# Attention scores from float32r parts in two row halves, with an even stream of maxima

**Profile.** How to read it: one execution, slowest core, us unless ns; L and a number is a source line. 1 busy time by engine, 2 the same in 40 slices (tenths; PEclk the granted TensorE clock), 3 DMA queues, 4 the chain that set the end, 5 groups by cost and what they waited for, 6 DMA issues and landing times.

```text
span 4168.4 us, 77022 instructions
## 1 busy us (share of the span) xinstructions
PE 3465.9 (83%) x18304; PEld 1611.5 (39%) x18304; DVE 2594.4 (62%) x7908; ACT 1982.6 (48%) x4384; POOL 1938.9 (47%) x2503
## 2 busy tenths in 40 slices
PE   8999999945536888888898888888888898888887
PEld 5555555533422333333333333333333333333332
DVE  3444444332125777778777777777777777777775
ACT  2333333311102656565565555656555565556555
POOL 1111111147735656555565655556555565555552
PEclk9999999967667999999999999999999999999999
DMA  3222222246642232221322222222222322222221
GB/s 111 91 91 91 91 91 86 81 147 150 152 101 47 56 82 68 61 73 49 83 50 78 74 59 74 53 80 67 62 67 56 80 52 79 70 60 74 53 73 43
DMA packets 273935, 323.28 MB, mean 78 GB/s; under 512 B 81520, under 2 KB 198000, under 8 KB 273280
## 3 DMA queue, kind: packets, MB, share of 16 engines
q1 hardware_dynamic: 214112, 219.92, 18.8%
q0 software_dynamic: 54816, 81.91, 8.8%
q10 hardware_dynamic: 4608, 16.78, 1.0%
HBM read 115.38 MB, written 83.92 MB: 48 GB/s over the span
## 4 chain that ended last, share of the span: by engine, by line
PE 43%; DVE 10%; issue 9%; ACT 6%; SPq 1%; DVEq 1%; POOL 0%; DMA 0%; ACTq 0%; POOLq 0%
PE ps_o L1350 14%; PE ps_m L1321 11%; PE ps_s L1337 10%; PE ps_x L1296 4%; ACT probs L1126 4%; DVE unmasked L1183 3%; DVE mx L1186 3%; PE ps_x L1364 2%; PE ps_x L1310 1%; DVE mx L1191 1%; DVE s_d L1227 1%; DVE mx L1183 1%; ACT y_d L1100 1%; DVE m_rest L1197 1%; ACT L1126 0%
## 5 line engine op out<-in xcount | busy, mean ns | idle before, releaser
L1126 ACT ACTIVATE probs<-ps_s 128x512 f32<-128x512 f32 (+3 forms) x3072 | 1298.4, 497 | 796.1 <-PE ps_s L1337 787.3
L1183 DVE CUSTOM_DVE_ANT_0 unmasked<-ps_m,later 128x128 bf16<-128x128 f32 (+3 forms) x2048 | 963.9, 486 | 505.2 <-PE ps_m L1321 485.2
L1337 PE MATMUL ps_s<-qs,ks 99*128 99x512 bf16 (+3 forms) x3072 | 871.8, 349 | 171.9 <-ACT probs L1126 118.7
L1321 PE MATMUL ps_m<-ks,qs 96*128 96x512 bf16 (+3 forms) x3072 | 897.1, 338 | 89.0 <-DVE mx L1183 42.5
L1186 DVE TENSOR_REDUCE mx<-ps_m 128x1 f32<-128x512 f32 x1024 | 702.7, 686 | 136.4 <-PE ps_m L1321 133.6
L1000 POOL TENSOR_SCALAR_AFFINE_SELECT probs<-probs 128x512 f32<-128x512 f32 x512 | 332.4, 649 | 933.0 <-ACT probs L1126 932.1
L1350 PE MATMUL ps_o<-probs,v 128*32 128x512 f32 (+3 forms) x6144 | 697.8, 528 | 11.0 <-ACT o_sum L1094 10.6
L1337 PEld LDWEIGHTS ps_s<-qs,ks 99*128 99x128 bf16 x3072 | 288.1, 99 | 755.6 <-ACT probs L1126 496.1
L1321 PEld LDWEIGHTS ps_m<-ks,qs 96*128 96x128 bf16 x3072 | 282.8, 99 | 730.8 <-DVE mx L1183 300.1
L388 PE MATMUL ps_gu<-xnT,w_gu 128*128 128x512 f32 x1024 | 454.0, 599 | 10.6 <-DVE act L314 10.6
L1296 PE MATMUL ps_x<-xT,w_qk 128*128 128x512 f32 x512 | 287.1, 646 | 57.7 <-DMA bias<-in_L_attn_b_proj_dram 41.2
(11 more groups left out here) (109 smaller groups left out, 4057.3 us busy)
## 6 DMA issues: line engine op xcount, KB each, us to landing
qs<-part SPq DMA_DIRECT2D x1280, 32.0 KB, 2.0
ks<-part SPq DMA_DIRECT2D x1280, 32.0 KB, 2.0
x_t<-in_L_attn_x_dram SPq DMA_DIRECT2D x32, 512.0 KB, 4.1
table_dram<-xn SPq DMA_DIRECT2D x32, 512.0 KB, 3.0
xnT_dram<-xnT ACTq DMA_DIRECT2D x32, 512.0 KB, 2.8
y_dram<-y_t POOLq DMA_DIRECT2D x32, 512.0 KB, 3.4
e_w_gu<-fn_expert_gate_up_w_dram SPq DMA_DIRECT2D x64, 256.0 KB, 3.0
xT<-xnT_dram SPq DMA_DIRECT2D x32, 512.0 KB, 4.0
```

The source lines that it names most:

```text
L1126: act.activation(probs[:, u % NPROBS, h, 0:w], ps_s[:, (u * GH + h) % NBUF, 0:w], ACT.Exp, scale=HD ** -0.5).then_inc(p_done, 1)
L1183: dve.tensor_tensor_reduce(unmasked[:, c % NBUF, 0:w], ps_m[:, c % NBUF, 0:w], later[:, HALF - w:HALF], 1.0, LOWEST, ALU.add, ALU.max, mx[ ...
L1321: pe.matmul(ps_m[:, c % NBUF, 0:w], qs[g][0:NT, h, qt * P:(qt + 1) * P], ks[g][0:NT, h, kh * HALF:kh * HALF + w], start=True, stop=True).t ...
L1337: pe.matmul(ps_s[:, (u * GH + h) % NBUF, 0:w], ks[g][0:NT + NPART, h, kt * P:(kt + 1) * P], qs[g][0:NT + NPART, h, q0:q0 + w], start=True, ...
```

**Old kernel.**

- time, median of three runs (lowest to highest): 4171.36 us (4155.34 to 4177.1)
- profiled execution, its own time: 4170.02 us
- its span in the profile: 4168.4 us
- TensorE (PE) busy: 3465.9 us, 83%
- VectorE (DVE) busy: 2594.4 us, 62%
- ScalarE (ACT) busy: 1982.6 us, 48%
- GpSimd (POOL) busy: 1938.9 us, 47%
- granted TensorE clock, mean share of full speed: 0.921

**Reference program.**

```python
xn = layernorm(x)                          # x: 16 sequences x 1024 tokens x 256, float32
# causal attention, 16 heads of 16
Q, K = apply_rope(Q), apply_rope(K)
attn = einsum('bqhd,bkhd->bhqk', Q, K) * scale
attn = softmax(where(causal, attn, NEG_INF), axis=-1)
s = einsum('bhqk,bkhd->bqhd', attn, V).reshape(B, S, dim) @ w_proj + b_proj
g = silu(moe_ffn(xn))                      # 64 experts, top 8, and a shared expert
x = x + s * g
```

**Change tried.** Queries and keys are split into two float32r parts in place of three bf16 parts. Three products of parts are stacked in 48 rows, with two rows for the negated maximum; even heads lie in rows 0 to 63, odd heads in rows 64 to 127. A product of under 256 columns is widened to 256. One chunk of the maxima follows each score product, evenly over the pass, starting 16 chunks ahead. The transposes go: the numerators and the denominators (the latter 16 times over, from columns of ones in the values' tile) are moved by DMA, VectorE takes one reciprocal of 128 x 512 for each half and pair of passes, and GpSimd multiplies. The bias of the projection becomes a product of its own on TensorE, the gate's product is written in place, and the last addition goes to GpSimd. ScalarE makes one cast in place of two for each half of a group.

```diff
-TERMS_Q = (0, 1, 0, 2, 0, 1)
-TERMS_K = (0, 0, 1, 0, 2, 1)
-NT = len(TERMS_Q) * HD
-NPART = 3
+TERMS_Q = (0, 0, 1)
+TERMS_K = (0, 1, 0)
+NTERM = len(TERMS_Q)
+NT = NTERM * HD
+NPART = 2
+SIDE = 64
...
+EARLY = 16
+LAG = 2
 NBUF = 3
 NPROBS = 3
-LAG = 2
-POOL_TERMS = (5,)
+WIDE = 2 * P
...
-        qs = [sb(f"qs{g}", [P, GH, S], BF16) for g in range(NG)]
-        ks = [sb(f"ks{g}", [P, GH, S], BF16) for g in range(NG)]
+        hi = [sb(f"hi{turn}", [P, 2, HALF], F32R) for turn in range(2)]
+        lo = [sb(f"lo{turn}", [P, 2, HALF], F32R) for turn in range(2)]
+
+        qs = [sb(f"qs{g}", [P, 2, S], F32R) for g in range(NG)]
+        ks = [sb(f"ks{g}", [P, 2, S], F32R) for g in range(NG)]
...
+        def chunk(c):
+
+            pair, rest = c // (NCH // 2), c % (NCH // 2)
+            qt, kh = CHUNKS[rest // 2]
+            return pair, rest % 2, qt, kh, min(HALF, (qt + 1) * P - kh * HALF)
...
-                def stack(g, q):
...
+                def stack(g, q, some):
+                    for h, t in some:
+                        r = SIDE * (h % 2) + t * HD
+                        for dst, src, row in ((qs[g], (hi, lo)[TERMS_Q[t]], h * HD),
+                                              (ks[g], (hi, lo)[TERMS_K[t]], GD + h * HD)):
+                            sp.dma_start(dst[r:r + HD, h // 2, :].bitcast(F32),
+                                         src[g % 2][row:row + HD].bitcast(F32).rearrange("p a n -> p (a n)")
+                                         ).then_inc(stacked[g], 16)
...
-                def move_heads(g, q, half):
-
-                    pool.wait_ge(norm_done, q * 2 + (half + 1))
+                def move_heads(b, g, q, half):
+
+                    pool.wait_ge(o_done, q * 2 + (half + 1))
...
                     pool.sem_inc(waited, 1)
-                    for h in range(GH):
-                        r = (g % 2) * GD + h * HD
-                        pool.dma_start(oT[r:r + HD, g // 2, half * HALF:(half + 1) * HALF],
-                                       o_norm[32 * h:32 * h + HD, half]).then_inc(o_in[half], 16)
+                    r = (g % 2) * GD
+                    for dst, lines in ((oT[:, g // 2, half], ((0, 0, 16), (16, 48, 32), (48, 112, 16))),
+                                       (o_den[:, half], ((0, 16, 32), (32, 80, 32)))):
+                        for to, at, n in lines:
+                            pool.dma_start(dst[r + to:r + to + n], o_sum[at:at + n, half]).then_inc(o_in[half], 16)
+
+                def normalise(b, c, half):
+
+                    k = b * 2 + c
+                    pool.wait_ge(den_done[half], k + 1)
+                    pool.sem_inc(waited, 1)
+                    pool.tensor_tensor(oT[:, c, half], oT[:, c, half], o_den[:, half], ALU.mult).then_inc(norm_done[half], 1)
...
-                def normalise(b, g, q, half):
...
+                def invert(b, c, half):
+
+                    k = b * 2 + c
+                    dve.wait_ge(o_in[half], (k + 1) * (2 * NO_IN))
+                    dve.reciprocal(o_den[:, half], o_den[:, half]).then_inc(den_done[half], 1)
+
+                def gate(b, j):
 
                     k = b * 4 + j
...
+                    dve.tensor_tensor(y_d[:, j], ps_x[:, :].rearrange("p (t d) -> p t d", t=2), y_d[:, j],
+                                      ALU.mult).then_inc(gated, 1)
...
+                def max_scores(g, q, i):
+
+                    c = (EARLY + i) % NCH
+                    pair, side, qt, kh, w = chunk(c)
+                    n = NCH + EARLY + i
+                    if not (known(q) and q == 0 and n < NBUF):
+                        pe.wait_ge(mx_done, q * NCH + (n - NBUF + 1))
+                    r = slice(SIDE * side, SIDE * side + NT)
+                    wide = max(w, WIDE)
+                    pe.matmul(ps_m[:, n % NBUF, 0:wide], qs[g][r, pair, qt * P:(qt + 1) * P],
+                              ks[g][r, pair, kh * HALF:kh * HALF + wide], start=True, stop=True).then_inc(mx_ps, 1)
...
-                def scores(g, q, u, h, free):
+                def scores(g, q, i, free):
+                    u, h = i // GH, i % GH
                     half, kt = UNITS[u]
                     w = width(u)
-                    q0 = half * HALF + HALF - w
+                    wide = max(w, WIDE)
+                    q1 = (half + 1) * HALF
                     if free is not None:
                         pe.wait_ge(p_done, free)
-                    pe.matmul(ps_s[:, (u * GH + h) % NBUF, 0:w], ks[g][0:NT + NPART, h, kt * P:(kt + 1) * P],
-                              qs[g][0:NT + NPART, h, q0:q0 + w], start=True, stop=True).then_inc(s_ps, 1)
+                    r = slice(SIDE * (h % 2), SIDE * (h % 2) + NT + NPART)
+                    pe.matmul(ps_s[:, i % NBUF, 0:wide], ks[g][r, h // 2, kt * P:(kt + 1) * P],
+                              qs[g][r, h // 2, q1 - wide:q1], start=True, stop=True).then_inc(s_ps, 1)
...
+                        for i in range(NS):
+                            u = i // GH
...
+                            scores(g, q, i, None if (first and g == 0 and i < NBUF) else q * NS + (i - NBUF + 1))
...
+                            if i % GH == 1:
                                 if u >= LAG:
                                     values(g, q, u - LAG)
...
+                            if seeks(last, g, i):
+                                ahead = 1 + (EARLY + i) // NCH
+                                mb, mg, _ = target(b, g, ahead)
+                                if (EARLY + i) % NCH == 0:
+                                    pe.wait_ge(stacked[mg], (mb + 1) * NSTACK)
+                                max_scores(mg, q, i)
```

More of the change, by code:

```diff
@@ L7 @@
 F32 = mybir.dt.float32
+F32R = mybir.dt.float32r
 BF16 = mybir.dt.bfloat16
@@ L821, in attention, with known @@
         masked_before = [sum(diagonal(w) for w in range(u)) for u in range(NU + 1)]
[L823 to L849, removed]
+        def chunk(c):
+            pair, rest = c // (NCH // 2), c % (NCH // 2)
+            qt, kh = CHUNKS[rest // 2]
+            return pair, rest % 2, qt, kh, min(HALF, (qt + 1) * P - kh * HALF)
+        def known(q):
+            return isinstance(q, int)
         def per_batch(engine, body):
@@ L861, in target, with projects, projects_values, seeks @@
             return b + t // NG, t % NG, b * NG + t
+        def projects(last, g):
+            return not (last and g >= NG - AHEAD)
+        def projects_values(last, g):
+            return g == 0 or (g == 2 and not last)
+        def seeks(last, g, i):
+            return not last or g + 1 + (EARLY + i) // NCH < NG
         with nc.Block() as block:
@@ L905, in send @@
[L905 to L908, removed]
+                        for side in range(2):
+                            r, n = SIDE * side + NT + j, (j * 2 + side) * 2 * QT
+                            sp.dma_start(qs[g][r:r + 1].bitcast(F32).rearrange("o a (t n) -> o (a t) n", n=P),
+                                         m_rows[n:n + 2 * QT].bitcast(F32)).then_inc(m_in[g], 16)
@@ new lines, in stack_hi, with stack_rest, send @@
+                def stack_hi(g, q):
+                    if not known(q) or q >= NG:
+                        sp.wait_ge(s_ps, (q - (NG - 1)) * NS)
+                    sp.wait_ge(hi_done, q * 2 + 2)
+                    stack(g, q, STACKS[0:FIRST_STACKED // 2])
+                def stack_rest(g, q):
+                    sp.wait_ge(lo_done, q * 2 + 2)
+                    stack(g, q, STACKS[FIRST_STACKED // 2:])
+                def send(b):
+                    for j in range(4):
+                        sp.wait_ge(out_done, b * 4 + (j + 1))
+                        sp.dma_start(out[bass.ds(b * S + j * 2 * P, 2 * P)].rearrange("(t p) d -> p t d", p=P),
+                                     y_d[:, j]).then_inc(out_sent, 16)
@@ L929, in body @@
                                 sp.dma_start(y_d[:, j], y_dram[tok].rearrange("(t p) d -> p t d", p=P)).then_inc(xd_in[j], 16)
-                        if g == 0 and not first:
-                            for j in range(4):
-                                send(b - 1, j)
+                        if g == 0 and not last:
+                            sp.wait_ge(v_ps, (b + 1) * 4)
+                            load_xT(b + 1)
+                        if projects(last, g):
+                            stack_hi(tg, tq)
@@ L933, in body @@
                         if not (last and g == NG - 1):
                             place_maxima((g + 1) % NG, q + 1)
-                        if not (last and g >= NG - AHEAD):
-                            tb, tg, tq = target(b, g, AHEAD)
-                            stack(tg, tq)
+                        if projects(last, g):
+                            stack_rest(tg, tq)
                 per_batch(sp, body)
[L939 to L942, removed]
+                send(B - 1)
@@ L1048, in _ @@
-                per_batch(pool, body)
-                move_heads(NG - 1, B * NG - 1, 1)
+                        hide_later(q, 0)
```

(139 more changed lines are left out.)

571 lines of the change are left out of this document (229 added, 342 removed).

**Forecast.** TensorE was taken to bound each attention pass (39.5 of 45.2 us); 32 to 33 us plus 3 us of waits gave about 36 us, so 64 x 9.2 = 589 us off 4171, about 3590 us (3350 to 3950).

**Effect.** The kernel now needs 12.6% more time.

The changed kernel takes 4700.27 us (median of 4 runs, 4664.23 to 4710.1) where the kernel before takes 4170.67 us: 1.126 times as long, with a 95% interval of 1.1189 to 1.1331. The forecast of 3590 us had the wrong sign.

A forecast was written before the change was run, and what follows sets the result against it.

The forecast's parts named there:

- The step that failed: Score products in attention: neighbours in different row halves overlap in part, 27.6 us a pass becoming about 20 us.
- The overlap: Score products on TensorE: neighbours in different row halves run partly together, leaving TensorE about 32 to 33 us a pass.
- the forecast of 36 us: Attention pass: TensorE's 32 to 33 us plus 3 us of waits, about 36 us after 45.2 us.
- the 27.6 us: TensorE time of the two score products per pass before the change, 13.6 us and 14.0 us.
- The sum of 30 us for VectorE: VectorE per attention pass: maxima 26.0 us, most of its other 8 us lost, one wide reciprocal added; estimated 30 us.
- The stream and the normalising: Attention on VectorE: one chunk per score product removes end-of-pass slack; four transposes and two multiplications per pass go.
- The rival that was named: Score products: float32r takes 0.56 us per 512 columns, halves don't overlap; pass 50 to 54 us, about 4600 us; slower: 0.13.

**Why the prediction was wrong.**

**The main cause.** The change confines each score product to 48 or 50 of 128 rows, after 96 and 99, and TensorE is then granted half its clock for most of the attention: 2029 of 3333 us, after 320 of 2813 us. At half clock a pass takes about 60 us, at full clock about 43 us, before as after. 64 passes at full clock would have been 64 x 42.9 = 2746 us, so 587 us of the changed attention are the clock's; of the attention before it is 2813 - 64 x 42.4 = 99 us. The difference, 488 us, is nearly all of the 520 us by which the attention grew. That the narrow products bring the clock down was shown from both sides. In the changed kernel, with every score product taken over 112 and 114 rows, the clock was 0.941 and the time 4129.27 us; over 48 and 50 rows in one half, with the same number of products, the same columns and order, 0.727 and 5155.13 us. And the kernel before, its bf16 products cut to 48 rows with every instruction kept, fell from 0.92 to 0.715 and took 5046.49 us. (The run over all rows and this one also have a factor of 1e-7 in the exponential; one kept the clock and one lost it, so the factor alone does not decide it.)

**The step that failed: products in half the rows were counted as a gain, at an unchanged clock.** The prediction said that products in the two halves would overlap, that 27.6 us of them a pass would become about 20 us, and that TensorE would then need 32 to 33 us. It took the clock of 0.93 from a stretch of the profile of before as if it would stay. Instead the clock went with the rows of the products: at half of it TensorE alone was busy for 57 us a pass. The trace of before could not show this, since all its large products fill 96 rows or more.

**The records show no idle time when the clock is down.** In one stretch of the changed kernel TensorE is busy for 39.68 of 40 us with the clock at half throughout. The Trainium skill (TensorE: Matmul & The Clock Gate, Part 1) says that a hardware monitor sets the clock by how busy the engine has been, and warns of idle gaps. The busy time of the trace's records does not agree with that: of two kernels with the same products the one busy for 979 of 1000 us had a clock of 0.71, and the one busy for 916 us, but with products over 112 and 114 rows, 0.97.

**The overlap came, and did not pay at full clock.** In the changed kernel more than half of the products of maxima start together with a score product in the other half. The overlap is worth something: with all products in one half the kernel took 5155.13 us, after 4700.27 us, most of it at half clock (73.3 us a pass there, after 60.4). But at full clock a pass took 42.9 us, and 42.3 us where the products ran one after the other over all rows, so the forecast of 36 us was wrong even there. Three things stand in its way. First, the 27.6 us added up two rows of before whose records already overlapped in the pipeline: the two together cover 1465 us of TensorE's time, 1465 / 64 = 22.9 us a pass. At full clock the two cover 18.8 us of a pass in the changed kernel, near the 20 us of the forecast, but after 21.9 us, so the saving is about 3 us and not 7.6 (rough, as the stretches at full clock do not hold the same parts of a pass). Second, the sum had no term for what products over half the rows cost at the projections between them, which go over all rows. From one projection to the next, with one product of maxima and one score product between, it takes 1.48 us at full clock in the changed kernel, 1.66 us with both products in one half, and 1.27 us over all rows: the overlap saves 0.18 us there and the half rows cost 0.39 us. TensorE's busy time at full clock is 37.9 us a pass, after 36.4 us, and not 32 to 33. Third, the reciprocal of 128 x 512, to which the prediction gave no length of its own, takes 3346 ns, and with 16 columns in place of 512 the kernel with all rows went from 4129.27 to 4012.83 us, 1.8 us a pass. The sum of 30 us for VectorE was right (30.9 us a pass at full clock); that one long step would lie on the path was not foreseen. What else lies in the 5 us a pass in which TensorE waits was not taken apart.

**The stream and the normalising were judged with the right sign.** With the new stream and normalising but bf16 products in 96 rows, the kernel took 4119.67 us, 0.988 times the time before (0.9845 to 0.9922). The prediction counted on both to shorten VectorE's work and the waits; together they are worth 4173.63 - 4119.67 = 54 us, with what the split into two parts instead of three gives, which was not tried alone.

**The rival that was named had nearly the time, by luck, and not the mechanism.** It said that float32r would stream at half the rate (0.56 us for 512 columns) and that the halves would not overlap, 4600 us. The halves overlapped, and float32r was only somewhat slower than bf16: 439 and 359 ns a product over all rows at a clock of 0.941, 348 and 348 ns for bf16 in the same stream at 0.908, with 5% fewer columns; in a stretch of 80 us at full clock its products of 512 columns took 462 and 397 ns. What was halved, for most of the attention, is the clock of everything on TensorE: the float32 projection of queries and keys, which the change left alone, went from 646 to 806 ns a record.

**What stays open.** What about the narrow products brings the clock down is not shown. Every kernel that lost the clock both fills fewer rows in its score products and pays for the change between these and the projections; no run separates the two. More products of the same kind raised the clock to 0.818 (each product of maxima issued twice, 4824.02 us), so rows alone are not all that counts. Where between 50 and 96 rows the clock is lost was not tried, nor was a form that fills both halves and keeps the heads apart.

**What to carry to other kernels.**

Before rows of TensorE are freed by a leaner split of operands, look at the granted clock and at how many rows the products fill: with products over 48 and 50 of 128 rows a TensorE whose records show almost no idle time was granted half its clock for 61% of the attention, and 1026 us lay between two kernels whose products differ only in rows. Fewer rows did not make a product shorter either: the bf16 products of 512 columns took 0.38 us at full clock over 96 and 99 rows, and 0.38 us over 48. Rows that would be empty were better filled with further terms here (4119.67 us with 96 rows of bf16 terms, 4700.27 us with the two halves). Count the places where products over half the rows meet a projection over all of them, and do not add up busy times of products whose records overlap. And compare passes at equal clock first (time by clock level, work done at each): that separates a clock loss from a slower schedule in one step.

**What the runs showed of the hardware that was not expected.**

- A TensorE whose records cover 39.68 of 40 us can stay at 1.2 GHz all the time. With products over 112 and 114 rows the clock was 0.97 in a stretch of 1000 us, with the same products over 48 and 50 rows 0.71.
- Where products over 48 and 50 rows stand between two projections of 128 x 128 x 512, the sequence takes 0.39 us longer at full clock than with the same products over 112 and 114 rows (1.66 us after 1.27 us). Also at full clock, a float32 record of the projection takes 697 ns directly behind a product over 48 or 50 rows and 593 or 594 ns behind one over 98 or 114 in the same stream. At the products with the values, 128 rows by 32 columns, no such difference shows.
- Doubling the number of products of maxima in the changed kernel cost 124 us in all, 1.9 us a pass for 48 products, because the clock rose from 0.75 to 0.818 (1403 us of the attention at half clock, after 2029).
- A reciprocal of 128 x 512 float32 on VectorE takes 3346 ns, where a maximum over 512 columns from the accumulators takes 686 ns. The Trainium skill (VectorE: DVE Perf Modes, the walkthrough of the 8-slice pipeline) describes the reciprocal as an iterative division with a repeat count of 8. The trace fits that, without showing the repeats: it takes 3346 / 686 = 4.9 times as long as a reduction of the same size.
- Weight loads of float32r take about twice those of bf16: 194 ns a load of 128 columns at a clock of 0.941, with 112 and 114 rows, after 99 ns before at 0.921.
